# Where an index copy stands in a stream of indirect gathers, and what the gathers wait for

## The chip, the cores and the metric

The kernel runs on 1 core of one Trainium2 chip. The metric is device time in microseconds (us). The kernel before takes 4603.98 us, the median of 3 runs (4602.0 to 4604.27).

## What is computed

One message-passing layer over a graph of 12,500 nodes and 400,000 edges, in float32. Each node has 64 scalars and 32 vectors of three axes (160 numbers). Cut to what matters:

```python
h_s = s @ lin1_ws * a * _inv(64)                       # per node
h_v = einsum('nci,cd->ndi', v, lin1_wv) * a * _inv(32)
hid = silu(edge_scalars @ fc_w1 * _inv(64))            # per edge
w1, w2, w3, w4, w5 = split(hid @ fc_w2 * _inv(64))     # 64, 64, 32, 32, 32 wide
es, ev = h_s[edge_src], h_v[edge_src]                  # the gather
mid_s = concat(w1*es*e0, w4*einsum('eci,ei->ec', ev, e1)*_inv(3))
mid_v = concat((w2*es)*e1, w3*ev*e0, w5*cross(ev, e1)*_inv(2))
agg = segment_sum(mid, edge_dst)                       # edges are sorted by edge_dst
out = layernorm(x + gate(x @ sc + agg @ lin2))
```

Here `_inv(d)` is one over the root of d, `a` is a number per node, and `e0`, `e1` are the four edge attributes. What the change touches is the gather: for every edge the row of 160 numbers of its source node, out of a table of 12,500 rows in HBM.

## The kernel before, in words

There are three blocks, one after the other. `setup_block` projects the nodes and stores the table `h_table`. `edge_block` goes over the edges. `node_block` applies the last linear layers, the gates and the layer norm. A barrier stands between two blocks.

In the edge block the edges are cut into 3128 tiles of 128, one edge per partition. Four tiles are a quad (782 quads), and two quads are a pair (391 pairs). A quad passes over the engines like this:

- **ACT** starts the load of the edge scalars, `es`, by the line 591.
- **PE** makes the hidden layer (`psx`, line 751), **ACT** its silu (`hid`, 597), **PE** the weights of the edges (`psw`, 760).
- **POOL** gathers the source rows into `rows`, one indirect DMA for each tile, so four for a quad (line 556). The list of row numbers of a tile is a column of `idx`. A small copy on POOL (line 546) fills eight columns of `idx`, one pair, from `src_cols`.
- **DVE** multiplies weights and rows into `prod` (lines 480, 490, 491), and makes the two masks `sel` (677) and `shifts` (686).
- **PE** sums the edges of a tile by destination (`pst_e`, 769), **ACT** copies the sums (`tsum`, 612), **PE** places them in a window of nodes (`psg`, 779 and 781), **ACT** copies that out (`aggsb`, 607), and **SP** stores it.

`rows` and `idx` are rings of 8 quads (`RING`), that is of 4 pairs. `prod`, `psw` and the other tiles between the engines are double buffers. The order on each engine is the order in which the code is written; nothing is scheduled by a planner. The engines meet at counting semaphores. Those that matter here are `idx_ready` (index copies finished), `rows_loaded[u]` (gathers landed in ring slot u), `prod_ready` (quads whose products are done, so whose rows are no longer needed) and `tiles_summed` (quads whose tiles PE has summed).

POOL has one stream, `pair(I, v, ...)`, for the pair `v` of the turn `I` of the ring. A wait is followed by a `sem_inc` on a semaphore that nobody waits for (`order_seen`); it is handled by POOL's sequencer and is not in the rows as busy time. The first 4 pairs are unrolled, then a hardware loop (`Fori`) has 4 pairs in its body, and 3 pairs close the block.

Of the kernel before, what the change touches and what calls it, by code (L numbers as in the profile page):

```python
# [12 lines left out]
ds = bass.ds  # L13
# [15 lines left out]
QT = 4  # L29
# [4 lines left out]
RING = 8  # L34
ROUNDS = QUADS // RING
REST = QUADS - ROUNDS * RING
# [362 lines left out]
def edge_block(nc, io, m):  # L399

    with ExitStack() as ctx:
        def sb(name, shape, dt=F32):
            return ctx.enter_context(nc.sbuf_tensor(name, shape, dt))

        def sem(name):
            return ctx.enter_context(nc.semaphore(name))
# [3 lines left out]
        idx = sb("idx", [P, RING * QT], I32)  # L410
        rows = sb("rows", [P, RING * QT, F])
# [24 lines left out]
        hid_ready = sem("hid_ready")  # L436
        w_ready = sem("w_ready")
        idx_ready = sem("idx_ready")
        order_seen = sem("order_seen")
        loads_seen = sem("loads_seen")  # L440
        rows_loaded = [sem(f"rows_loaded{u}") for u in range(RING)]
        hot_ready = sem("hot_ready")
        prod_ready = sem("prod_ready")
        shifts_ready = sem("shifts_ready")
        tiles_summed = sem("tiles_summed")
# [93 lines left out]
        @block.gpsimd  # L539
        def _(pool):  # L540
            miss = pool.value_load(m.misses[0:1, 0:1], min_val=0, max_val=CHECKS * P)

            def copy_indices(I, v):

                slots = slice(2 * QT * v, 2 * QT * v + 2 * QT)
                nc.gpsimd.tensor_copy(idx[:, slots], m.src[:, ds((I * RING + 2 * v) * QT, 2 * QT)]).then_inc(idx_ready, 1)  # L546

            def pair(I, v, following, early):

                if not early:  # L550
                    pool.wait_ge(tiles_summed, I * RING + 2 * v - 2)
                pool.wait_ge(idx_ready, RING // 2 * I + v + 1)
                pool.sem_inc(order_seen, 1)
                for j in range(2 * QT):
                    slot = 2 * QT * v + j
                    nc.gpsimd.indirect_dma_start(  # L556
                        out=rows[:, slot, :], out_offset=None, in_=m.h,
                        in_offset=bass.IndirectOffsetOnAxis(ap=idx[:, slot:slot + 1], axis=0)).then_inc(rows_loaded[slot // QT], 16)
                    if following and j == QT - 1:
                        last = v == RING // 2 - 1  # L560
                        copy_indices(I + 1 if last else I, 0 if last else v + 1)

            with pool.If(miss == 0):
                copy_indices(0, 0)
                for v in range(RING // 2):
                    pair(0, v, True, v < 2)
                with pool.Fori(1, ROUNDS) as I:
                    for v in range(RING // 2):
                        pair(I, v, True, False)
                for v in range(REST // 2):  # L570
                    pair(ROUNDS, v, v < REST // 2 - 1, False)
            with pool.Else():
                with pool.Fori(0, TILES) as t:
                    pool.wait_ge(g_idx, t + 1)
                    pool.sem_inc(g_seen, 1)
                    nc.gpsimd.indirect_dma_start(
                        out=rows[:, 0, :], out_offset=None, in_=m.h,
                        in_offset=bass.IndirectOffsetOnAxis(ap=idx[:, 0:1], axis=0)).then_inc(g_rows, 16)
                    pool.wait_ge(g_copy, t + 1)
                    pool.sem_inc(g_seen, 1)  # L580
                    nc.gpsimd.indirect_dma_start(
                        out=m.agg, out_offset=bass.IndirectOffsetOnAxis(ap=row[:, 0:1], axis=0),
                        in_=gsum[:], in_offset=None, compute_op=ALU.add).then_inc(g_added, 16)
# [503 lines left out]
def build(nc, io):  # L1087

    with ExitStack() as ctx:
# [26 lines left out]
        m.mv = sb("mv", [P, 3, 3 * V])  # L1116
        setup_block(nc, io, m)
        edge_block(nc, io, m)
        node_block(nc, io, m)

# [35 lines left out]
```

## Time and profile before

| | |
|---|---|
| median of 3 runs | 4603.98 us |
| the profiled execution's own time | 4602.0 us |
| its span, first to last instruction | 4600.2 us |
| mean granted TensorE clock | 0.994 |
| setup block, up to the first index copy of the edge block | 142.94 us |
| first to last gather of the edge block | 144.09 to 4143.35 us |
| start of the node block's first load | 4159.66 us |

A row of a timeline gives the start (us from the span's start), the duration (us), the engine, the line, the operation with the tile written and the tiles read, and in brackets how long the engine was idle before it and what ended that. "issue" means that the engine waited for nothing that the profile shows. The duration of an indirect DMA on POOL is the time in which POOL is occupied with it, not the time in which the rows travel.

### The profile page before, as it was taken

The page shows a single profiled execution, that of the slowest core. Times are in us where ns is not written, and L with a number is a line of the kernel's source. Part 1 is how long each engine was busy: PE and PEld are TensorE (multiplying, and loading weights), DVE is VectorE, ACT ScalarE, POOL GpSimd, SP SyncE. Part 2 cuts the span into 40 slices and gives each one's busy share as a digit, 9 for nine tenths or more (in the row PEclk, how much of TensorE's full clock was granted, in tenths as well). Part 3 has the DMA queues.
Part 4 walks back from the last instruction along what each step waited for, and adds up shares of the span by engine and source line. Part 5 has one row for each costly group of instructions (what it writes and reads, how often), then busy time and mean ns, then how long its engine had stood idle before and what let it go on. Part 6 is the DMA issues. An engine that isn't in the chain of part 4 may idle for free. (4 is left out here: it accounts for less than half of the span.)

```text
span 4600.2 us, 79932 instructions
## 1 busy us (share of the span) xinstructions
PE 4195.6 (91%) x17609; PEld 1941.0 (42%) x17609; DVE 2528.3 (55%) x7615; ACT 1771.1 (39%) x5088; POOL 3093.7 (67%) x3529
## 2 busy tenths in 40 slices
PE   8899999999999999999999999999999999998996
PEld 6433333333333333333333333333333333335774
DVE  3355555555555555555555555555555555554556
ACT  2344444444444444444444444444444444441221
POOL 0577777777777777777777777777777777770000
PEclk9999999999999999999999999999999999999998
DMA  5543434443434343343334444434344433433444
GB/s 151 161 107 105 107 105 107 105 107 105 107 105 107 105 107 106 106 105 107 106 106 107 105 107 105 107 105 107 105 107 105 107 106 106 107 103 109 125 130 129
DMA packets 431352, 506.88 MB, mean 110 GB/s; under 512 B 71411, under 2 KB 359568, under 8 KB 430948
## 3 DMA queue, kind: packets, MB, share of 16 engines
q0 software_dynamic: 150144, 256.45, 21.5%
q1 hardware_dynamic: 152658, 133.76, 10.9%
q10 hardware_dynamic: 128530, 116.45, 8.4%
q8 instruction: 7, 0.11, 0.0%
q14 instruction: 13, 0.11, 0.0%
HBM read 426.32 MB, written 80.06 MB: 110 GB/s over the span
## 5 line engine op out<-in xcount | busy, mean ns | idle before, releaser
L556 POOL DMA_INDIRECT rows<-h_table,idx x3128 | 3014.6, 964 | 907.8 <-issue 834.4
L480 DVE TENSOR_TENSOR prod<-psw,rows 128x384 f32<-128x384 f32 (+2 forms) x3128 | 1213.1, 450 | 1711.7 <-DMA rows<-h_table,idx 1681.2
L607 ACT ACTIVATE aggsb<-psg 32x160 f32<-32x160 f32 x3128 | 923.5, 295 | 2129.8 <-PE psg L781 2100.3
L760 PE MATMUL psw<-fc,hid 128*128 128x480 f32 x3128 | 1390.2, 567 | 0.0
L769 PE MATMUL pst_e<-prod,sel 128*32 128x448 f32 x6256 | 750.3, 551 | 313.2 <-DVE prod L491 312.6
L760 PEld LDWEIGHTS psw<-fc,hid 128*128 128x128 f32 x3128 | 595.4, 190 | 374.8 <-issue 334.1
L779 PE MATMUL psg<-tsum,shifts 128*128 128x448 f32 x1564 | 716.2, 540 | 1.3 <-ACT tsum L612 1.3
L781 PE MATMUL psg<-tsum,shifts 128*128 128x448 f32 x1562 | 715.3, 540 | 0.0
L751 PE MATMUL psx<-es,fc 128*128 128x256 f32 x1564 | 548.2, 432 | 19.1 <-DMA es<-in_esP 15.5
L769 PEld LDWEIGHTS pst_e<-prod,sel 128*32 128x32 f32 x6256 | 123.1, 108 | 877.3 <-DVE prod L491 870.1
L751 PEld LDWEIGHTS psx<-es,fc 128*128 128x128 f32 x1564 | 233.1, 188 | 591.7 <-issue 574.7
L612 ACT ACTIVATE tsum<-pst_e 128x448 f32<-128x448 f32 x782 | 425.5, 544 | 83.5 <-PE pst_e L769 39.5
L779 PEld LDWEIGHTS psg<-tsum,shifts 128*128 128x128 f32 x1564 | 297.0, 190 | 334.4 <-issue 331.5
L781 PEld LDWEIGHTS psg<-tsum,shifts 128*128 128x128 f32 x1562 | 297.1, 190 | 290.7 <-issue 290.7
L597 ACT ACTIVATE hid<-psx 128x256 f32<-128x256 f32 x782 | 300.3, 384 | 145.7 <-PE psx L751 98.9
L686 DVE TENSOR_TENSOR shifts<-shift,tile_offset 128x256 f32<-128x256 f32 x782 | 324.9, 415 | 0.0
L490 DVE TENSOR_TENSOR prod<-psw,rows 128x256 f32<-128x256 f32 x782 | 324.1, 414 | 0.0
L491 DVE TENSOR_TENSOR prod<-psw,rows 128x256 f32<-128x256 f32 x782 | 323.8, 414 | 0.0
L677 DVE TENSOR_TENSOR sel<-hot,e_cols 128x128 f32<-128x128 f32 x782 | 231.4, 296 | 52.9
L919 PE MATMUL pst<-ident,nag 128*32 128x128 f32 (+2 forms) x1764 | 186.8, 286 | 18.9 <-DMA nxv<-in_xT 18.6
L546 POOL COPY idx<-src_cols 128x8 int32 (+1 forms) x391 | 78.2, 200 | 142.2 <-issue 141.0
L919 PEld LDWEIGHTS pst<-ident,nag 128*32 128x32 f32 (+2 forms) x1764 | 120.5, 126 | 71.6 <-issue 23.0
(103 smaller groups left out, 1195.6 us busy)
## 6 DMA issues: line engine op xcount, KB each, us to landing
es<-in_esP ACTq DMA_DIRECT2D x782, 128.0 KB, 2.7
agg_table<-aggsb SPq DMA_DIRECT2D x782, 80.0 KB
rows<-h_table,idx POOLq DMA_INDIRECT x3128, 2.7
nag<-agg_table SPq DMA_DIRECT2D x24, 1280.0 KB, 6.2
h_table<-hrow ACTq DMA_DIRECT2D x24, 320.0 KB, 3.7
nxr<-in_x SPq DMA_DIRECT2D x24, 320.0 KB, 6.7
out<-y SPq DMA_DIRECT2D x24, 320.0 KB
e_cols<-in_e4T ACTq DMA_DIRECT2D x8, 686.0 KB, 9.7
```

Of the source, the lines that this page charges most:

```text
L480: return nc.vector.tensor_tensor(out, w_part, ev, ALU.mult)
L490: nc.vector.tensor_tensor(w2, w[:, :, 0:S].rearrange(halves, c=V), vec[:, :, 0:S].rearrange(halves, c=V), ALU.mult)
L491: return nc.vector.tensor_tensor(out[:, :, V * B1A:V * B1A + S], w[:, :, S + 3 * V:WN], vec[:, :, 0:S], ALU.mult)
L556: nc.gpsimd.indirect_dma_start(out=rows[:, slot, :], out_offset=None, in_=m.h, in_offset=bass.IndirectOffsetOnAxis(ap=idx[:, slot:slot + 1 ...
L607: ins = nc.scalar.activation(aggsb[r, b, :], picked(psg[r, :], k), ACT.Copy)
L612: nc.scalar.activation(tsum[:, b, :], pst[b][:, 0:PW], ACT.Copy).then_inc(tsum_copied, 1)
L686: nc.vector.tensor_tensor(shifts[:, b, :, :, :].rearrange("p h k n -> p h (k n)"), m.shift[:].rearrange("p k n -> p (k n)").unsqueeze(1).t ...
L751: nc.tensor.matmul(psx[:, b, 0:CH], m.fc1[:], es[:, b, :], start=True, stop=True).then_inc(hid_summed, 1)
L760: ins = nc.tensor.matmul(both[:, 0:256 + WN], hid[:, b, P * c:P * c + P], m.fc2[:], start=True, stop=True)
L769: ins = nc.tensor.matmul(pst[b][W * j:W * j + W, 0:PW], sel[:, b, j, :, :], prod[:, b, j, :], start=True, stop=True, tile_position=(0, W * j))
L779: ins = nc.tensor.matmul(psg[:, 0:PW], shifts[:, b, 0, :, :], tsum[:, b, :], start=True, stop=not before)
L781: ins = nc.tensor.matmul(psg[:, 0:PW], shifts[:, b, 1, :, :], tsum[:, 1 - b, :], start=False, stop=True)
```

## The change

The index copy moves. Before, the copy for the next pair stands in the middle of a pair's eight gathers, behind the fourth. After it, each pair begins with its own index copy, and its eight gathers follow in one piece. The wait for `idx_ready`, which the first gather of a pair always had, is thus a wait for the copy that stands directly ahead of it on the same engine.

The wait that guards the ring changes too. Before, the gathers of the pair that begins with quad q wait until PE has summed q - 2 quads (`tiles_summed`), from the third pair on. After it, they wait until DVE has made the products of q - 6 quads (`prod_ready`), from the fifth pair on, and the index copy stands behind this wait.

```diff
-            def copy_indices(I, v):
-
-                slots = slice(2 * QT * v, 2 * QT * v + 2 * QT)
-                nc.gpsimd.tensor_copy(idx[:, slots], m.src[:, ds((I * RING + 2 * v) * QT, 2 * QT)]).then_inc(idx_ready, 1)
-
-            def pair(I, v, following, early):
-
-                if not early:
-                    pool.wait_ge(tiles_summed, I * RING + 2 * v - 2)
+            def pair(I, v, free):
+
+                q = I * RING + 2 * v
+                if free:
+                    pool.wait_ge(prod_ready, q + 2 - RING)
+                    pool.sem_inc(prod_seen, 1)
+                nc.gpsimd.tensor_copy(idx[:, 2 * QT * v:2 * QT * v + 2 * QT], m.src[:, ds(q * QT, 2 * QT)]).then_inc(idx_ready, 1)
                 pool.wait_ge(idx_ready, RING // 2 * I + v + 1)
-                pool.sem_inc(order_seen, 1)
-                for j in range(2 * QT):
-                    slot = 2 * QT * v + j
+                pool.sem_inc(prod_seen, 1)
+                for j in range(2 * QT * v, 2 * QT * v + 2 * QT):
                     nc.gpsimd.indirect_dma_start(
...
-                    if following and j == QT - 1:
-                        last = v == RING // 2 - 1
-                        copy_indices(I + 1 if last else I, 0 if last else v + 1)
 
             with pool.If(miss == 0):
-                copy_indices(0, 0)
                 for v in range(RING // 2):
-                    pair(0, v, True, v < 2)
+                    pair(0, v, False)
                 with pool.Fori(1, ROUNDS) as I:
                     for v in range(RING // 2):
-                        pair(I, v, True, False)
+                        pair(I, v, True)
                 for v in range(REST // 2):
-                    pair(ROUNDS, v, v < REST // 2 - 1, False)
+                    pair(ROUNDS, v, True)
```

The other engines have the same instructions in the same order as before; the lines behind the changed function move up by 7, and the gathers go from line 556 to 553, the copy from 546 to 549.

POOL's instructions in the loop of the edge block, one pair and the beginning of the next, before. The wait in brackets belongs to the instruction at whose row it stands, and `x3` counts equal neighbours.

```order
L552 REGISTER_ALU [waits tiles_summed]
L556 DMA rows<-h_table,idx 128x160 [waits idx_ready]
L556 DMA rows<-h_table,idx 128x160 x3
L546 ISA
L546 COPY idx<-src_cols 128x8
L556 DMA rows<-h_table,idx 128x160 x4
L552 REGISTER_ALU [waits tiles_summed]
```

The same place in the changed kernel:

```order
L547 REGISTER_ALU
L549 ISA [waits prod_ready]
L549 COPY idx<-src_cols 128x8
L550 REGISTER_ALU
L553 DMA rows<-h_table,idx 128x160 [waits idx_ready]
L553 DMA rows<-h_table,idx 128x160 x7
L547 REGISTER_ALU
L549 ISA [waits prod_ready]
```

The copy has gone from four gathers ahead of the gather that waits for it to the place directly in front of it.

POOL's instructions at the start of the edge block, up to the third pair, before:

```order
L546 COPY idx<-src_cols 128x8
L556 DMA rows<-h_table,idx 128x160 [waits idx_ready]
L556 DMA rows<-h_table,idx 128x160 x3
L546 COPY idx<-src_cols 128x8
L556 DMA rows<-h_table,idx 128x160 x4
L556 DMA rows<-h_table,idx 128x160 [waits idx_ready]
L556 DMA rows<-h_table,idx 128x160 x3
L546 COPY idx<-src_cols 128x8
L556 DMA rows<-h_table,idx 128x160 x4
L556 DMA rows<-h_table,idx 128x160 [waits tiles_summed,idx_ready]
```

And in the changed kernel:

```order
L549 COPY idx<-src_cols 128x8
L553 DMA rows<-h_table,idx 128x160 [waits idx_ready]
L553 DMA rows<-h_table,idx 128x160 x7
L549 COPY idx<-src_cols 128x8
L553 DMA rows<-h_table,idx 128x160 [waits idx_ready]
L553 DMA rows<-h_table,idx 128x160 x7
L549 COPY idx<-src_cols 128x8
L553 DMA rows<-h_table,idx 128x160 [waits idx_ready]
```

The third pair no longer waits for `tiles_summed`, and from the second pair on each copy stands at its pair's head.

## Rows read from the trace of the kernel before

**Rows 1.** The page: busy us of the engines, share of the span, instructions.

```profile
PE 4195.6 (91%) x17609; PEld 1941.0 (42%) x17609; DVE 2528.3 (55%) x7615; ACT 1771.1 (39%) x5088; POOL 3093.7 (67%) x3529
```

**Rows 2.** Waits of all engines: engine, line, releaser; us in total, times, longest.

```profile
DVE prod L480 <- DMA rows<-h_table,idx: 1681.2, 775, 4.1
...
POOL rows L556 <- issue: 834.4, 2743, 0.3
...
PE pst_e L769 <- DVE prod L491: 312.6, 765, 3.4
...
POOL rows L556 <- PE pst_e L769: 10.2, 2, 9.9
```

**Rows 3.** Timeline of POOL in mid stage, one pair from copy to copy.

```profile
2005.32 1.16 POOL L556 DMA_INDIRECT rows<-h_table,idx  x1 [0.30 <-issue]
2006.48 0.20 POOL L546 COPY idx<-src_cols 128x8 int32 x1
2006.84 0.97 POOL L556 DMA_INDIRECT rows<-h_table,idx  x1 [0.16 <-POOL idx L546]
2008.12 0.95 POOL L556 DMA_INDIRECT rows<-h_table,idx  x1 [0.30 <-issue]
...
2011.87 0.95 POOL L556 DMA_INDIRECT rows<-h_table,idx  x1 [0.30 <-issue]
...
2016.69 0.20 POOL L546 COPY idx<-src_cols 128x8 int32 x1
```

**Rows 4.** Timeline of DVE and PE in the same stretch.

```profile
2008.16 1.55 DVE L480 TENSOR_TENSOR prod<-psw,rows 128x384 f32<-128x384 f32 x4 [1.94 <-DMA rows<-h_table,idx]
2010.43 0.96 PE L769 MATMUL pst_e<-prod,sel 128*32 128x448 f32 x8 [0.35 <-DVE prod L491]
```

**Rows 5.** Timeline of the edge block's first 35 us: POOL, PE and ACT.

```profile
142.94 0.19 POOL L546 COPY idx<-src_cols 128x8 int32<-128x8 int32 x1 [140.98 <-issue]
144.09 1.14 POOL L556 DMA_INDIRECT rows<-h_table,idx  x1 [0.96 <-POOL idx L546]
145.53 0.95 POOL L556 DMA_INDIRECT rows<-h_table,idx  x1 [0.30 <-issue]
...
148.03 0.94 POOL L556 DMA_INDIRECT rows<-h_table,idx  x1 [0.30 <-issue]
148.98 0.20 POOL L546 COPY idx<-src_cols 128x8 int32<-128x8 int32 x1
149.34 0.97 POOL L556 DMA_INDIRECT rows<-h_table,idx  x1 [0.16 <-POOL idx L546]
...
150.61 0.95 POOL L556 DMA_INDIRECT rows<-h_table,idx  x1 [0.31 <-issue]
...
172.15 0.96 PE L769 MATMUL pst_e<-prod,sel 128*32 128x448 f32 x8
...
173.50 0.54 ACT L612 ACTIVATE tsum<-pst_e 128x448 f32<-128x448 f32 x1
...
173.98 0.95 POOL L556 DMA_INDIRECT rows<-h_table,idx  x1 [9.86 <-PE pst_e L769]
...
176.79 0.96 PE L769 MATMUL pst_e<-prod,sel 128*32 128x448 f32 x8
```

**Rows 6.** Timeline of POOL: the fourth index copy, the last, and the last gather.

```profile
178.75 0.21 POOL L546 COPY idx<-src_cols 128x8 int32<-128x8 int32 x1
...
4129.05 0.20 POOL L546 COPY idx<-src_cols 128x8 int32<-128x8 int32 x1
...
4143.35 1.01 POOL L556 DMA_INDIRECT rows<-h_table,idx  x1 [0.30 <-issue]
```

**Rows 7.** Timeline in mid stage: a longer gather and DVE beside it.

```profile
2035.81 0.42 DVE L686 TENSOR_TENSOR shifts<-shift,tile_offset 128x256 f32<-128x256 f32 x1
...
2035.99 1.05 POOL L556 DMA_INDIRECT rows<-h_table,idx  x1 [0.30 <-issue]
2036.14 0.22 DVE L663 TENSOR_TENSOR hot<-win,dst_in_window 128x64 f32<-128x64 f32 x1
2036.50 0.29 DVE L677 TENSOR_TENSOR sel<-hot,e_cols 128x128 f32<-128x128 f32 x1
```

**Rows 8.** Timeline of PE at the end of the edge block.

```profile
4150.10 0.96 PE L769 MATMUL pst_e<-prod,sel 128*32 128x448 f32 x8 [3.44 <-DVE prod L491]
...
4153.13 1.70 PE L781 MATMUL psg<-tsum,shifts 128*128 128x448 f32 x2
```

**Rows 9.** Windows: stretch, its us, busy us of each engine, granted clock, DMA share, GB/s.

```profile
188.50:4143.50 3955.00, 3645.22 (x13958) 1530.89 (x13960) 2222.38 (x6590) 1633.99 (x4653) 3064.29 (x3488) 1.00 0.40 106
4143.50:4160.00 16.50, 6.57 (x24) 1.81 (x16) 3.02 (x10) 3.67 (x11) 0.86 (x1) 0.86 0.16 25
4160.00:4600.20 440.20, 385.90 (x3136) 296.71 (x3136) 240.76 (x884) 87.44 (x296) 0.00 (x0) 0.94 0.42 128
```

More of the change, by code:

```diff
@@ L438, in edge_block @@
         idx_ready = sem("idx_ready")
-        order_seen = sem("order_seen")
+        prod_seen = sem("prod_seen")
         loads_seen = sem("loads_seen")
@@ L541, in _ @@
             miss = pool.value_load(m.misses[0:1, 0:1], min_val=0, max_val=CHECKS * P)
-            def copy_indices(I, v):
-                slots = slice(2 * QT * v, 2 * QT * v + 2 * QT)
-                nc.gpsimd.tensor_copy(idx[:, slots], m.src[:, ds((I * RING + 2 * v) * QT, 2 * QT)]).then_inc(idx_ready, 1)
-            def pair(I, v, following, early):
-                if not early:
-                    pool.wait_ge(tiles_summed, I * RING + 2 * v - 2)
+            def pair(I, v, free):
[4 more added lines that the diff above has]
+                nc.gpsimd.tensor_copy(idx[:, 2 * QT * v:2 * QT * v + 2 * QT], m.src[:, ds(q * QT, 2 * QT)]).then_inc(idx_ready, 1)
                 pool.wait_ge(idx_ready, RING // 2 * I + v + 1)
-                pool.sem_inc(order_seen, 1)
-                for j in range(2 * QT):
-                    slot = 2 * QT * v + j
+                pool.sem_inc(prod_seen, 1)
+                for j in range(2 * QT * v, 2 * QT * v + 2 * QT):
                     nc.gpsimd.indirect_dma_start(
-                        out=rows[:, slot, :], out_offset=None, in_=m.h,
-                        in_offset=bass.IndirectOffsetOnAxis(ap=idx[:, slot:slot + 1], axis=0)).then_inc(rows_loaded[slot // QT], 16)
-                    if following and j == QT - 1:
-                        last = v == RING // 2 - 1
-                        copy_indices(I + 1 if last else I, 0 if last else v + 1)
+                        out=rows[:, j, :], out_offset=None, in_=m.h,
+                        in_offset=bass.IndirectOffsetOnAxis(ap=idx[:, j:j + 1], axis=0)).then_inc(rows_loaded[j // QT], 16)
             with pool.If(miss == 0):
-                copy_indices(0, 0)
                 for v in range(RING // 2):
-                    pair(0, v, True, v < 2)
+                    pair(0, v, False)
                 with pool.Fori(1, ROUNDS) as I:
                     for v in range(RING // 2):
-                        pair(I, v, True, False)
+                        pair(I, v, True)
                 for v in range(REST // 2):
-                    pair(ROUNDS, v, v < REST // 2 - 1, False)
+                    pair(ROUNDS, v, True)
             with pool.Else():
```

## The prediction, made before the changed kernel ran

> **What bounds the kernel now.** I read the page first, and it misleads. It shows PE busy for 91% of the span and POOL for 67% [rows 1], so PE looks like the engine that counts. The waits say otherwise [rows 2]: PE waits 765 times for DVE's products, 312.6 us in all, and DVE waits 775 times for the gathered rows, 1681.2 us in all. Both counts are close to the 782 quads. So nearly every quad goes the same way: rows late, products late, PE late. The timeline of DVE and PE shows one case: DVE starts on a quad 1.94 us after it could, when its rows land, and PE then stands for 0.35 us [rows 4].
>
> The question is then what makes the rows late, and the timeline of POOL answers it. In mid stage the gathers follow each other from start to start in 1.25 us (2006.84 to 2011.87 is four steps, the first of them, behind the index copy, 1.28), and POOL's idle time of 0.30 us between two is "issue", with no releaser [rows 3]. It waited for a semaphore of PE only twice in the whole run, once for 9.86 us near the start [rows 2, 5]. POOL is thus never held up by a buffer: 0.95 us of work and 0.30 us between two gathers are one fixed step, and the stage is as long as the sum of POOL's steps. From the fourth index copy at 178.75 to the last, the 391st, at 4129.05 there are 387 pairs [rows 6]: 10.21 us a pair, 5.10 us a quad. PE can do better. With products at hand it went from one quad's sums to the next in 176.79 - 172.15 = 4.64 us [rows 5]. It has about 0.46 us to spare in a quad, and it only follows.
>
> **What the change does to POOL, part by part.** Since POOL's stream is the path, each microsecond added to a pair counts, 390 times (the first pair already begins with its own copy).
>
> *The copy in mid pair goes.* Gather start to gather start across it is 149.34 - 148.03 = 1.31 us, and the next step is 1.27 us [rows 5]; two plain steps are 2.50. So the copy costs 0.08 us there, though it lasts 0.20: it runs where the 0.30 us between two gathers would be. Then 1.31 + 1.27 + 6 x 1.25 = 10.08 us, and the measured pair is 10.21. The missing 0.13 us is in the gather that is longer than the rest, 1.16 or 1.05 us for 0.95 [rows 3, 7], while DVE works on its masks.
>
> *The copy at the head of the pair comes.* The gather behind it must now wait for its completion. From the start of a pair's last gather to the start of the copy it stays 0.95 us (148.03 to 148.98), and the copy takes 0.20. Then comes a gap g until the first gather starts, then the step of 1.27 us, and six of 1.25. With the 0.13 us of DVE the pair is 0.95 + 0.20 + g + 1.27 + 7.50 + 0.13 = 10.05 + g. Before, g was 0.16, so a pair grows by g - 0.16 us.
>
> *What g is.* Two rows tell. The edge block's first pair has exactly the new order, a copy and then the gather that waits for it: the gap is 0.96 us [rows 5]. That gather is also the first of the program and takes 1.14 us where others take 0.95, so part of the gap may belong to a first time. The other row is the third pair, where the gather waited for PE: the matmuls end at 172.15 + 0.96 = 173.11 and the gather starts at 173.98, 0.87 us later, and it takes the usual 0.95 us [rows 5]. ACT, which waited for the same matmuls, starts at 173.50, so if the release was as late as that, POOL needed 0.48 us. These are the bounds: 0.48 and 0.96, and below them 0.16, a wait that costs nothing. I take 0.87: it is measured on a warm engine at the same instruction with the same kind of wait. Then a pair grows by 0.71 us, and 390 pairs by 277 us. The second `sem_inc` and the register steps of a pair I cost at nothing: they stand ahead of the copy or beside it, and the sequencer has the eight gathers' time to get to them. If that cover is missing at the loop's end, one pair in four gets a few tenths more, at most 98 x 0.3 = 29 us.
>
> *Who else is late.* Behind the waiting gather stand the pair's seven others, then the next copy. DVE waits for their rows, PE for DVE. A quad then takes 10.92 / 2 = 5.46 us. No other engine gets more work, so nothing hides the bubble.
>
> *The ring's wait changes.* The old wait never bound in mid stage. The pair whose first gather is at 2011.87 needed the sums up to three quads back, and PE's sum of the quad before last had started at 2010.43 [rows 3, 4]. The new one needs products of a quad seven back, older still. What it frees is the start: the stall of 9.86 us becomes 0.30, a gain of 9.56 us [rows 5]. As POOL sets the end, all of it counts once.
>
> *DVE beside the gathers.* In [rows 7] three DVE instructions of together 0.93 us run across one gather and its gap, and the gather takes 1.05 us for 0.95. DVE follows the landing of rows, so it keeps its place relative to the gathers, and I keep the 0.13 us; between 0 and twice as much it is 51 us either way. The Trainium skill's page "SBUF — State Buffer" (section Who interferes with whom) has a rule against such an overlap: a DVE instruction with two inputs in SBUF contends with a GpSimd instruction that reads SBUF, and whoever comes first has the shared port for its whole instruction. By that rule the gather of [rows 7] could be held for up to the whole 0.93 us, and a shift of phase could cost much more than 51 us; the trace has 0.10 us there, so here the rule does not hold in that strength, and the sum goes without it.
>
> *The rest.* The setup ahead of 142.94 us and the 440.20 us from 4160 on [rows 9] have no gathers and stay, as do the 16 us from the last gather to there.
>
> *The sum.* 277 - 10 = +267 us. The profiled execution took 4602.0 us, 2 us under the median of 3 runs; so 4869 us against it, and 4871 us against the median 4603.98. That is the predicted time, 5.8% slower.
>
> **The rivals.**
>
> *The wait costs nothing (g stays near 0.16).* It would take a completion that is seen while the sequencer has the gather ready. For it speaks the short gap behind a mid-pair copy; but that gather had no wait left, since its indices were copied five gathers earlier or more. Then only the start counts: 4604 - 10 = 4594 us, just faster than before.
>
> *PE is the bound, and the freer ring helps.* The 91% speaks for it. If POOL could run ahead and rows were never late, PE's 312.6 us of waiting would go: 4604 - 313 = 4291 us. Against it stands that POOL waits for nothing, so permission to run further ahead gives it nothing.
>
> *Each first gather is also as slow as the program's first.* The step from 144.09 to 145.53 is 1.44 us, 0.17 above the 1.27 I use. With g = 0.96 the pair grows by 0.80 + 0.17 = 0.97 us: 378 - 10 = +368, or 4972 us. For it: the instructions are in the same order there. Against: 0.95 us behind the wait at 173.98.
>
> *PE's clock falls.* After a wait of 3.44 us two matmuls took 1.70 us [rows 8] where they take 0.92, as in the window with a granted clock of 0.86 [rows 9], in part at 1.2 in place of 2.4 GHz. If the longer waits held it at the lower level, a quad would need about 1.8 x 4.64 = 8.4 us, and 782 x (8.4 - 5.1) = 2580 us would be added: 7180 us. Against: the added wait is under 1 us for each pair, and the granted clock was 1.00 through the stage with waits in nearly every quad.
>
> **How the numbers follow.** My forecast with g between 0.48 and 0.96 has 0.77, the slow first gather 0.12, the lower clock 0.02, the free wait 0.04, PE as the bound 0.02, and 0.03 stay for a g between 0.16 and 0.2. About 0.2%, 9 us, is what a measurement can tell from no change. With g = 0.48 it is 390 x 0.32 - 10 = +115 us, 4719 us; with 0.96, +302 us, 4906 us; with the slow first gather too, 4972 us. The two ends of the forecast are not equally near: 0.48 leans on ACT's start, which itself comes after the release. I cut the low end at g = 0.55 (390 x 0.39 - 10 = +142, 4746 us), and go up to the slow first gather, 4975 us. All of that is slower. Faster holds the free wait and PE as the bound, 0.06; within 0.2% the small rest, 0.03; slower 0.91.
>
> **What the new profile would show.** Step one is right if a pair on POOL is 10.9 us long, with a gap near 0.87 us between the index copy and the first gather, and the copy starting right at the end of the gather before it. Step two is right if the third pair's stall is gone and the fifth pair's wait finds its products done. DVE's wait for rows should grow by roughly 270 us and PE's wait for products from 313 to some 580 us, with the granted clock still at 1.00 and the last gather near 4410 us. I am wrong if the gap is 0.3 us or less, if POOL's gathers do not start back to back otherwise, or if the pair grows where no copy stands.

## The result, and the profile after

The changed kernel takes 4876.77 us, the median of 4 runs (4875.2 to 4877.79), against 4604.12 us before: a ratio of 1.0592, 95% interval 1.058 to 1.0604. The predicted time was 4871 us.

The head of the page of the changed kernel, the engines' busy time, and its groups for the gather and for the products' first line (busy us, mean ns of one, idle time before them):

```profile
span 4865.1 us, 80511 instructions
...
PE 4238.8 (87%) x17609; PEld 1960.6 (40%) x17609; DVE 2525.6 (52%) x7615; ACT 1760.2 (36%) x5088; POOL 3066.4 (63%) x3529
...
L553 POOL DMA_INDIRECT rows<-h_table,idx x3128 | 2987.5, 955 | 1201.2 <-issue 881.0
L480 DVE TENSOR_TENSOR prod<-psw,rows 128x384 f32<-128x384 f32 (+2 forms) x3128 | 1213.4, 450 | 1981.3 <-DMA rows<-h_table,idx 1918.5
```

The profiled execution took 4866.93 us, 10 us less than the median of the four timed runs. Sums over its rows are therefore held against 4602.0 us, the profiled execution of before: +265 us.

Every engine's share of the span fell [rows 1], POOL's too, from 67% to 63%, although POOL is what the kernel waits for. The busy share of an engine that sets the pace goes down when what is added is waiting. Its waits show what was added. The waits of the changed kernel (engine, line, releaser; us in total, times, longest):

```profile
DVE prod L480 <- DMA rows<-h_table,idx: 1918.5, 759, 4.5
...
POOL rows L553 <- issue: 881.0, 2735, 1.7
PE pst_e L762 <- DVE prod L491: 537.1, 664, 3.5
...
POOL rows L553 <- POOL idx L549: 319.7, 391, 1.0
```

Against [rows 2], DVE waits 237 us longer for rows and PE 224 us longer for products. POOL now waits for its own index copy, 391 times and 0.82 us each. The same wait before:

```profile
POOL rows L556 <- POOL idx L546: 63.3, 383, 1.0
```

And one number was not in the prediction: the longest "issue" gap ahead of a gather is 1.7 us, where it was 0.3.

The timeline of POOL in the changed kernel, from its first copy to the first gather of the second pair:

```profile
141.75 0.19 POOL L549 COPY idx<-src_cols 128x8 int32<-128x8 int32 x1 [139.78 <-issue]
142.89 1.14 POOL L553 DMA_INDIRECT rows<-h_table,idx  x1 [0.95 <-POOL idx L549]
...
151.84 0.94 POOL L553 DMA_INDIRECT rows<-h_table,idx  x1 [0.30 <-issue]
152.78 0.21 POOL L549 COPY idx<-src_cols 128x8 int32<-128x8 int32 x1
153.79 0.97 POOL L553 DMA_INDIRECT rows<-h_table,idx  x1 [0.81 <-POOL idx L549]
```

The copy starts the moment the last gather ends, and the gather behind it 0.81 us after the copy. The first pair has 0.95 us and a gather of 1.14 us, as in [rows 5]; the second has neither. So the row of the first pair was indeed that of a first time.

The long gap, by the same timeline in mid stage with the rows of PE and DVE that follow from it:

```profile
2094.63 0.20 POOL L549 COPY idx<-src_cols 128x8 int32 x1
2095.65 0.97 POOL L553 DMA_INDIRECT rows<-h_table,idx  x1 [0.81 <-POOL idx L549]
2098.28 0.94 POOL L553 DMA_INDIRECT rows<-h_table,idx  x1 [1.67 <-issue]
...
2103.89 1.55 DVE L480 TENSOR_TENSOR prod<-psw,rows 128x384 f32<-128x384 f32 x4 [4.40 <-DMA rows<-h_table,idx]
...
2106.16 1.49 PE L762 MATMUL pst_e<-prod,sel 128*32 128x448 f32 x8 [2.81 <-DVE prod L491]
2107.57 1.22 PE L744 MATMUL psx<-es,fc 128*128 128x256 f32 x2
```

The second gather of the pair starts 1.37 us late. Going through the timeline of the whole stage there are 35 such pauses, each exactly 88 gathers (11 pairs) behind the last, all at the second gather behind an index copy. Each passes on to DVE and PE: here PE stands for 2.81 us (2.73 to 2.93 at the 35), and its next matmuls are slow, 1.22 us for the usual 0.70. The windows around it (us, busy us by engine, granted clock, DMA share, GB/s):

```profile
2080.00:2098.00 18.00, 15.57 (x59) 6.49 (x57) 10.09 (x30) 6.33 (x18) 11.93 (x15) 1.00 0.38 106
...
2100.00:2110.00 10.00, 7.19 (x22) 3.05 (x21) 4.32 (x13) 2.71 (x8) 7.31 (x9) 0.83 0.35 93
```

The granted clock is 0.83 in the 10 us that hold the wait, that is the lower of its two levels (1.2 GHz) for a part of them. In steps of 2 us it is 1.00 up to the end of the wait, 0.61 and 0.53 in the two steps behind it, then 1.00 again. The sums after that start 4.64 us apart. Not every pause brings this: the clock fell behind 25 of the 35, and behind the other 10 it stayed at 1.00 after waits of the same length. It costs nothing here, since PE has that time to spare.

**Where the 265 us are**, all from the two profiled executions. The gap behind each copy: 319.7 us now; before, 63.3 us and 1 us that the list puts down to "issue"; +255 us. The pauses: 35 x 1.37 = +48 us. The gathers' own time, 3128 of 955 ns for 964: -27 us. The stall of the third pair: -10 us. The edge block begins 1 us earlier. Sum +265, measured +265.

### The profile page after: what moved, and what is told of

Same layout as the page of the kernel before. It is cut to its first block and busy times, and to the rows that moved or that the text cites. A ratio compares the mean times of both kernels' runs of the same rounds, so it can differ in the third digit from the quotient of the medians.

```text
span 4865.1 us, 80511 instructions
## 1 busy us (share of the span) xinstructions
PE 4238.8 (87%) x17609; PEld 1960.6 (40%) x17609; DVE 2525.6 (52%) x7615; ACT 1760.2 (36%) x5088; POOL 3066.4 (63%) x3529
## 5 line engine op out<-in xcount | busy, mean ns | idle before, releaser
L480 DVE TENSOR_TENSOR prod<-psw,rows 128x384 f32<-128x384 f32 (+2 forms) x3128 | 1213.4, 450 | 1981.3 <-DMA rows<-h_table,idx 1918.5
L753 PE MATMUL psw<-fc,hid 128*128 128x480 f32 x3128 | 1418.2, 577 | 0.0
L762 PE MATMUL pst_e<-prod,sel 128*32 128x448 f32 x6256 | 761.1, 559 | 537.3 <-DVE prod L491 537.1
L753 PEld LDWEIGHTS psw<-fc,hid 128*128 128x128 f32 x3128 | 607.5, 194 | 388.1 <-issue 344.7
L744 PE MATMUL psx<-es,fc 128*128 128x256 f32 x1564 | 559.0, 440 | 18.6 <-DMA es<-in_esP 15.0
```

The costliest lines, as they stand in the source:

```text
L480: return nc.vector.tensor_tensor(out, w_part, ev, ALU.mult)
L744: nc.tensor.matmul(psx[:, b, 0:CH], m.fc1[:], es[:, b, :], start=True, stop=True).then_inc(hid_summed, 1)
L753: ins = nc.tensor.matmul(both[:, 0:256 + WN], hid[:, b, P * c:P * c + P], m.fc2[:], start=True, stop=True)
L762: ins = nc.tensor.matmul(pst[b][W * j:W * j + W, 0:PW], sel[:, b, j, :, :], prod[:, b, j, :], start=True, stop=True, tile_position=(0, W * j))
```

## The experiments

My theory was: POOL's stream is the path; the whole loss stands behind the wait for the engine's own copy; the new ring wait costs nothing and gives the start back. What was open was the pauses and why the gathers had become shorter. Times are medians. Where I give a gather's mean by its place in the pair, it is the mean over some 380 pairs of the profile's POOL rows; a gather undisturbed takes 0.947 us, and 0.970 right behind a copy.

### The copies back in mid pair, the new ring wait kept

```diff
-                if free:
-                    pool.wait_ge(prod_ready, q + 2 - RING)
-                    pool.sem_inc(prod_seen, 1)
-                nc.gpsimd.tensor_copy(idx[:, 2 * QT * v:2 * QT * v + 2 * QT], m.src[:, ds(q * QT, 2 * QT)]).then_inc(idx_ready, 1)
                 pool.wait_ge(idx_ready, RING // 2 * I + v + 1)
...
+                    if following and j == 2 * QT * v + 3:
+                        last = v == RING // 2 - 1
+                        copy_indices(I + 1 if last else I, 0 if last else v + 1, free or last)
```

Here `copy_indices` holds the four lines that went, the wait on `prod_ready` and the copy.

> The changed kernel with the index copies back in the middle of the pair (behind the fourth gather) and the new wait on the products kept, now ahead of the copy. My theory (the copy directly ahead of the gather that waits for it costs 0.66 us a pair and the pause of 1.67 us in every 11th pair, the freed start gives 9.6 us): the pair on POOL falls back to 10.2 us, the pauses are gone, time about 4604 - 10 = 4594 us. The rival, that the new wait or its extra semaphore step is what costs: the time stays near 4877 us.

4590.57 us, against 4601.09 us for the kernel before on the same chip: ratio 0.9975 (0.9965 to 0.9985). POOL's waits in this kernel:

```profile
POOL rows L556 <- issue: 833.4, 2736, 0.3
...
POOL rows L556 <- POOL idx L549: 64.6, 391, 1.0
```

The pair is 10.21 us, no pause is left, and the freed start is worth the 10 us that it was put at. So the ring wait is free, and the position of the copy carries the whole loss.

### The kernel before with only the copy moved to the head

```diff
                 if not early:
                     pool.wait_ge(tiles_summed, q - 2)
+                    pool.sem_inc(order_seen, 1)
+                nc.gpsimd.tensor_copy(idx[:, 2 * QT * v:2 * QT * v + 2 * QT], m.src[:, ds(q * QT, 2 * QT)]).then_inc(idx_ready, 1)
                 pool.wait_ge(idx_ready, RING // 2 * I + v + 1)
...
-                    if following and j == QT - 1:
-                        last = v == RING // 2 - 1
-                        copy_indices(I + 1 if last else I, 0 if last else v + 1)
```

> The kernel before with only the index copy moved to the head of its pair; the gathers still wait for tiles_summed, from the third pair on. My theory: the whole loss is here, and the stall of 9.6 us at the start stays, so 4877 + 10 = 4887 us, with a gap of 0.82 us behind each copy and 35 pauses of 1.67 us. The rival that the new ring wait is the cause gives about 4604 us. If the pauses of 1.67 us belong to the wait on the products, they are absent and the time is about 4839 us.

4884.35 us, ratio 1.0613 (1.0595 to 1.063). The POOL timeline of this kernel has the old stall ahead of the third pair's copy, then the new gap:

```profile
172.43 0.19 POOL L549 COPY idx<-src_cols 128x8 int32<-128x8 int32 x1 [8.64 <-PE pst_e L762]
173.43 0.97 POOL L553 DMA_INDIRECT rows<-h_table,idx  x1 [0.81 <-POOL idx L549]
```

It also has 35 pauses, at the same pairs (15, 26, 37, ...) as the changed kernel. They do not belong to the wait on the products. One half of the change alone makes the loss, the other half alone the gain.

### The copy at the head, but for the next pair

```diff
+                if following:
+                    last = v == RING // 2 - 1
+                    copy_indices(I + 1 if last else I, 0 if last else v + 1, free or last)
                 pool.wait_ge(idx_ready, RING // 2 * I + v + 1)
```

> The index copy stands where the changed kernel has it, at the head of a pair and between the same two gathers, but it is the copy for the next pair, so that the gather behind it waits for a copy made eight gathers ago. If the wait for the engine's own last instruction is the cost, the gap behind the copy is 0.16 us, the pauses are hidden, and the time is that of the kernel with the copy in mid pair, 4591 us. If the place of the copy at the pair's boundary costs (beside the loop's branch and the ring wait), it stays above 4700 us.

4584.3 us, ratio 0.9958 (0.9942 to 0.9975). The instructions stand as in the changed kernel, copy between the eighth and the first gather, and the POOL timeline reads:

```profile
2006.18 1.13 POOL L559 DMA_INDIRECT rows<-h_table,idx  x1 [0.30 <-issue]
2007.31 0.20 POOL L549 COPY idx<-src_cols 128x8 int32 x1
2007.67 0.97 POOL L559 DMA_INDIRECT rows<-h_table,idx  x1 [0.16 <-POOL idx L549]
```

0.16 us in place of 0.81, and no pause. This is the cleanest pair of runs: same place, only which copy the gather waits for differs, and it is worth 292 us.

### One gather between the copy and the wait

The copy stands behind the seventh gather of a pair (`j == 2 * QT * v + 6`), all else as with the copies in mid pair.

> The changed kernel with the index copy behind the seventh of the eight gathers, so that one gather stands between a copy and the gather that waits for it. If what costs is only the way from the copy's completion to the next gather's start (0.82 us), one gather of 1.25 us hides it: about 4594 us. If the sequencer needs a queue of several gathers ahead of it to hide the pauses of 1.67 us in every 11th pair, some of their 48 us stay: up to 4642 us. If only a lead as long as the queue helps (four or five gathers), the time stays above 4700 us.

4628.21 us, ratio 1.0055 (1.0038 to 1.0072): by its time the second of the three answers, that some of the pauses' 48 us stay. The gap of 0.81 us is hidden, but two things stay. First, all 35 pauses are still there, 88 gathers apart and at the same pairs, with gaps of 0.94 to 1.17 us for 1.67:

```profile
397.76 0.20 POOL L549 COPY idx<-src_cols 128x8 int32 x1
398.12 0.97 POOL L556 DMA_INDIRECT rows<-h_table,idx  x1 [0.16 <-POOL idx L549]
399.40 0.94 POOL L556 DMA_INDIRECT rows<-h_table,idx  x1 [0.30 <-issue]
401.41 0.95 POOL L556 DMA_INDIRECT rows<-h_table,idx  x1 [1.06 <-issue]
```

Together they are 27 us beyond the usual 0.30. Second, the copies are slower here, 245 ns on average for 199, 18 us in all. It is 70 of the 391 that are slow, with 0.35 to 0.50 us. This kernel's trace has each of them beside a `shifts` mask on DVE that starts at almost the same time, and each ends 0.03 to 0.06 us behind the end of that mask:

```profile
624.96 0.49 POOL L549 COPY idx<-src_cols 128x8 int32 x1
...
625.00 0.42 DVE L686 TENSOR_TENSOR shifts<-shift,tile_offset 128x256 f32<-128x256 f32 x1
```

So a slow copy waited for the mask; where the copy starts a little earlier it takes 0.20 us and the mask up to 0.47 for 0.41. The profiled executions of this kernel and of the one with the copies in mid pair differ by 45 us (4637.89 and 4593.05), about the sum of the two. The median, 4628.21, lies 10 us below the profiled execution; how these terms are there is not known.

### A copy for every quad

```diff
-                nc.gpsimd.tensor_copy(idx[:, 2 * QT * v:2 * QT * v + 2 * QT], m.src[:, ds(q * QT, 2 * QT)]).then_inc(idx_ready, 1)
-                pool.wait_ge(idx_ready, RING // 2 * I + v + 1)
+                nc.gpsimd.tensor_copy(idx[:, QT * u:QT * u + QT], m.src[:, ds(q * QT, QT)]).then_inc(idx_ready, 1)
+                pool.wait_ge(idx_ready, q + 1)
                 pool.sem_inc(prod_seen, 1)
-                for j in range(2 * QT * v, 2 * QT * v + 2 * QT):
+                for j in range(QT * u, QT * u + QT):
```

> The changed kernel with twice as many index copies, each half as wide: one at the head of every quad, directly ahead of the four gathers, the first of which waits for it. Counted from the changed kernel's rows, a quad is 0.95 + 0.20 + 0.81 + 1.27 + 2 x 1.25 + 0.06 = 5.79 us, against 5.46, so 782 x 0.33 = 260 us more: 5137 us. If the cost belonged to the number of indices copied and not to the number of waits, the time would stay at 4877 us. The pauses of 1.67 us: if they are tied to a count of gathers they stay 88 gathers apart; if they are tied to what the sequencer goes through, they come closer together, since a pair has more instructions now.

5151.69 us, ratio 1.1199 (1.1182 to 1.1216), 15 us above the sum. POOL's waits in this kernel:

```profile
POOL rows L553 <- issue: 760.6, 2340, 1.7
POOL rows L553 <- POOL idx L549: 636.0, 782, 1.0
```

782 waits of 0.81 us: twice the waits, twice their cost, for the same indices copied in total. The pauses are 35 again and 88 gathers apart, though 22 copies now lie between two.

### One more sequencer step behind every gather

```diff
                         in_offset=bass.IndirectOffsetOnAxis(ap=idx[:, j:j + 1], axis=0)).then_inc(rows_loaded[j // QT], 16)
+                    pool.sem_inc(prod_seen, 1)
```

> The changed kernel with one more sequencer step, an increment of a semaphore that nobody waits for, behind every gather. The step is hidden behind the gathers, so each pair stays at 10.9 us. It tells what the pauses of 1.67 us hang on: tied to a count of gathers (or of descriptors, or to a clock of some 120 us), they stay 11 pairs apart and the time at 4877 us; tied to the number of instructions that the sequencer goes through (some 13 a pair now, 21 then), they come about every 7th pair, 55 of them, and the time grows by 20 x 1.37 = 27 us, to 4904 us.

4876.61 us, the changed kernel's time. 35 pauses, 88 gathers apart, 0.09 us longer:

```profile
294.55 0.97 POOL L553 DMA_INDIRECT rows<-h_table,idx  x1 [0.81 <-POOL idx L549]
297.28 0.95 POOL L553 DMA_INDIRECT rows<-h_table,idx  x1 [1.76 <-issue]
```

So they do not hang on the number of instructions that the sequencer passes. Nor on time: 11 pairs are 120 us in the changed kernel and 128 us with a copy for every quad.

### Four more gathers ahead of the first pair

```diff
             with pool.If(miss == 0):
+                nc.gpsimd.tensor_copy(first[:], m.src[:, 0:QT]).then_inc(first_ready, 1)
+                pool.wait_ge(first_ready, 1)
+                pool.sem_inc(prod_seen, 1)
+                for j in range(QT):
+                    nc.gpsimd.indirect_dma_start(
+                        out=extra[:, j, :], out_offset=None, in_=m.h,
+                        in_offset=bass.IndirectOffsetOnAxis(ap=first[:, j:j + 1], axis=0)).then_inc(extra_loaded, 16)
                 for v in range(RING // 2):
                     pair(0, v, False)
```

> The changed kernel with four gathers more ahead of the first pair, into a tile that nobody reads (about 5 us more work, with their own index copy and wait some 6 us). The pauses of 1.67 us came every 88 gathers in three kernels, at each the second gather behind a wait. With four more gathers ahead they fall on the sixth gather of a pair. If a pause is a step of the sequencer that is hidden when the engine has gathers queued, it is gone or shorter there: 4877 + 6 - 48 = 4835 us. If the pause is in the engine itself or tied to the place behind a wait, 35 pauses of 1.67 us stay, 4883 us.

4877.22 us, ratio 1.0594 (1.0576 to 1.0611). The expectation of 4835 us fell. There are 35 pauses, and they have not stayed at their number in the stream of gathers. They moved by four, with the pairs, and stand at the second gather behind the wait as before:

```profile
300.32 0.97 POOL L557 DMA_INDIRECT rows<-h_table,idx  x1 [0.81 <-POOL idx L553]
302.96 0.94 POOL L557 DMA_INDIRECT rows<-h_table,idx  x1 [1.67 <-issue]
```

So a pause doesn't fall on a fixed gather of the stream. A count of gathers is not ruled out by this. Suppose that it runs out at one gather and that its pause shows only at the next second gather behind a wait. The first pause stands at the 114th gather in the changed kernel, where the last such place before it is the 106th; at the 114th with a copy for every quad, where it is the 110th; and here at the 118th, where it is the 110th. A count that runs out between the 111th and the 114th gather, and every 88 from there, fits all of them. That the time isn't 6 us longer lies within the intervals of the two ratios (1.0576 to 1.0611 here, 1.058 to 1.0604 for the changed kernel), which are 11 to 16 us wide.

### The copies on DVE, and on ACT

```diff
                 all_products(prod[:, b, :, :], psw[b], vec, QT).then_inc(prod_ready, 1)
+                if ahead and b == 1:
+                    nc.vector.tensor_copy(idx[:, QT * (u - 1):QT * (u + 1)],
+                                          m.src[:, ds((q - 1 + RING) * QT, 2 * QT)]).then_inc(idx_ready, 1)
...
```

> The changed kernel with no index copy on POOL at all: DVE makes the copy for a pair four pairs ahead, behind the products that free its slots, and POOL only gathers. My theory (POOL's stream is the path): the copy's 0.08 us a pair goes too, so 4594 - 31 = 4563 us, and the pair is 10.1 us. If POOL were not the path, or if the copy costs DVE what it saved POOL, the time is 4594 us or more. Faster than both kernels in the first case.

4598.68 us, ratio 0.9996 (0.9986 to 1.0005): no gain over before, and 8 us more than with the copies on POOL in mid pair. POOL has no copy any more and no gap longer than 0.32 us in the loop, yet its pair is 10.22 us. The gathers have grown to 973 ns on average:

```profile
L552 POOL DMA_INDIRECT rows<-h_table,idx x3128 | 3042.1, 973 | 1094.1 <-issue 952.0
```

The fourth gather of a pair has a mean of 1.096 us for 1.040 before. The timeline shows such a gather behind DVE's copy and beside its masks:

```profile
2004.85 0.16 DVE L677 COPY idx<-src_cols 128x8 int32 x1
2004.92 0.42 DVE L681 TENSOR_TENSOR shifts<-shift,tile_offset 128x256 f32<-128x256 f32 x1
...
2005.11 1.04 POOL L552 DMA_INDIRECT rows<-h_table,idx  x1 [0.30 <-issue]
2005.26 0.22 DVE L655 TENSOR_TENSOR hot<-win,dst_in_window 128x64 f32<-128x64 f32 x1
```

So I moved the copies on to ACT. Its loop is written out for four turns, so that the ring's slot is fixed:

```diff
                 copy_tiles(q, b)
+                if ring is not None and b == 1:
+                    nc.scalar.activation(idx[:, 2 * QT * ring:2 * QT * ring + 2 * QT],
+                                         m.src[:, ds((q - 1 + RING) * QT, 2 * QT)], ACT.Copy).then_inc(idx_ready, 1)
...
```

> As the kernel with the index copies on DVE, but ACT makes them, behind its copy of the tile sums, four pairs ahead. On DVE the copy moved the masks onto the gathers, and the fourth gather of a pair grew from 1.04 to 1.10 us, which ate what POOL had won. ACT leaves DVE's order as in the kernel before, so the fourth gather should be 1.04 us again, the pair 10.12 us and the time 4591 - 30 = 4561 us. If the gathers grow for another reason (any copy on another engine), it stays near 4598 us.

4581.62 us, ratio 0.9956 (0.9943 to 0.997). Faster than both kernels, but 20 us short of the sum. The gathers take 968 ns on average:

```profile
L552 POOL DMA_INDIRECT rows<-h_table,idx x3128 | 3027.4, 968 | 1094.3 <-issue 952.0
```

The fourth fell to 1.03 us, but the eighth grew from 0.98 to 1.03. The pair is 10.18 us for 10.21: of the 0.08 us that the copy had cost on POOL, 0.03 are won. The rest is in the longer gathers; that DVE's masks fall on them differently now is read from the timeline and not tested in this kernel.

### Without DVE's masks

```diff
-                nc.vector.tensor_tensor(
-                    hot[:, u // 2 % 2, :, :], m.win[:, 0:W8].unsqueeze(1).to_broadcast([P, 2 * QT, W8]),
...
+                dve.sem_inc(hot_ready, 1)
...
-                nc.vector.tensor_tensor(
-                    sel[:, b, :, :, :], hot[:, u // 2 % 2, QT * b:QT * b + QT, :].unsqueeze(2).to_broadcast([P, QT, K4, W8]),
...
-                nc.vector.tensor_tensor(
-                    shifts[:, b, :, :, :].rearrange("p h k n -> p h (k n)"),
...
+                dve.sem_inc(shifts_ready, 1)
...
```

In the part that is not shown `sel` and `shifts` are set to zero once. Without the masks the output is not the layer's.

> The kernel with the copies in mid pair and the new ring wait, without DVE's masks: the instructions that make hot, sel and shifts are left out in the edge block, and the masks are zeros, so the output is not the reference's. It tells whether these instructions make the fourth and the eighth gather of a pair longer (1.04 and 0.98 us for 0.95). If so, all gathers take 0.95 us, the pair loses 0.12 us and the time falls from 4591 to about 4545 us. If the long gathers come from something else (the transfers, PE), both stay and so does the time.

4546.66 us, ratio 0.9883 (0.9868 to 0.9898). All gathers of a pair have a mean of 0.947 or 0.948 us, but for 0.970 behind the copy, and the pair is 10.09 us: the sum 1.31 + 1.27 + 6 x 1.25 = 10.08 of the prediction. The 0.12 us a pair are the masks' doing. DVE's products run beside the gathers here as before and lengthen none.

```profile
L556 POOL DMA_INDIRECT rows<-h_table,idx x3128 | 2967.2, 949 | 899.0 <-issue 834.0
```

## Why the prediction was near, and which of its steps failed

**POOL's stream is the path, and PE's 91% means nothing here: right.** The change added 265 us to POOL, and the kernel grew by 265 us. The rival "PE is the bound" would have been seen in the copies in mid pair with the freer ring: 10 us gained, not 313.

**The gap g: right in kind, 0.05 us too large.** I took 0.87 us from the wait for PE; it is 0.81 to 0.82, 255 us in place of 277. The other bounds were further off: ACT's start (0.48) too low, the first pair (0.96) too high, and the first pair's slow gather did not repeat, so that rival is out. "The wait costs nothing" is out too.

**"The step of 1.27 us, and six of 1.25": the step that failed.** The sum had the gathers behind the first as fixed steps, and it put the sequencer at nothing, with at most 29 us at the loop's end. Nothing happens at the loop's end, but every 11th pair has a pause of 1.37 us at its second gather, 48 us in all. The sum has no term for it. One of the prediction's own signs of being wrong, that "POOL's gathers do not start back to back otherwise", thus came true 35 times. That the steps of the sequencer cost nothing holds by itself: eight more in a pair left the time as it was. The rows of before could not show the pause: with the copies ahead of their use it is absent (before, copies in mid pair, copy for the next pair), with one gather of lead it is partly hidden, and with no lead it is whole. What fits is that something on the way to the engine takes longer there, and that it is unseen as long as the engine has gathers queued, that is handed to it and not begun. That would also be why the longest "issue" gap in [rows 2] was 0.3 us; no run shows the queue itself. What causes the pause is open: it is not a count of instructions and not time. A count of gathers remains possible, if the pause may show a few gathers late. Loads of instructions don't explain it by number: the page has 7 and 13 packets on the two instruction queues for the whole run, before and after, and there are 35 pauses.

**"I keep the 0.13 us of DVE": off by 0.07 us.** In the changed kernel's profiled execution the excess was 0.05 us a pair (the eighth gather 0.998 us, the fourth 0.950), 27 us less. With the added gap DVE's masks may fall partly into it; that was not tested. In three other kernels with this gap (the copy alone moved, the sequencer steps, the four gathers) it was 0.06 to 0.07 us. This may be a part of the 10 us between the profiled execution and the median; no second execution of the changed kernel was profiled. The bound of 51 us held it.

**The total fell within 6 us because these errors cancel:** -22 for g, +48 for the pauses, -27 for DVE, against the profiled execution's +265 and my +267. The nearness of the total is luck in part.

**The start: right.** The stall is gone and is worth 10 us forth (copies in mid pair against before). Back, it is 8.64 us by the row of the stall in the kernel with the copy alone moved; the medians differ by 8 us there, which their intervals do not tell from nothing.

**The signs to look for.** A pair of 10.9 us: 10.92. Last gather near 4410: 4408.44. DVE's wait for rows should have grown by some 270 us: it grew by 237, and all idle time ahead of line 480, waits for PE included, by 270 (1711.7 to 1981.3). PE's wait for products some 580 us: 537.1; the other 43 us are in PE's busy time, which grew by 43 us with the slower matmuls. "The granted clock still at 1.00" was wrong: the mean went from 0.994 to 0.983. I had compared the added wait of an average pair with the 3.44 us of [rows 8], and not asked for the longest single one. At a pause it is 2.81 us, and that was enough for slow matmuls. The rival's mechanism is thus real, behind 25 of the 35 pauses, and its price was nil, as PE catches up.

**The port rule of "SBUF — State Buffer".** In the Trainium skill, its section "Who interferes with whom" has DVE instructions with two inputs in SBUF contend with a GpSimd instruction that reads SBUF; that one side holds the ports for its whole instruction, it says of DVE's two-port modes. The kernel without the masks, which are such instructions with two inputs, agrees in kind: they are what lengthens the gathers. On a gather the size stays far below a lock for the whole instruction: 0.12 us a pair, with 1.64 us of masks in a pair (two of 0.42, two of 0.29, one of 0.22). For the small index copy it is otherwise: the 70 slow copies of the kernel with one gather between last until their mask is over. The prediction's "here the rule does not hold in that strength" is thus right for the gathers and not for every instruction on POOL.

## What to carry to other kernels

When an engine's stream is the path, keep each wait at least a few instructions behind what it waits for, even if both are on the same engine. Directly behind a copy of 0.20 us the wait cost 0.65 us more each time, 255 us here, and 48 us of pauses came with it that do not show with four gathers or more between. One gather between hides the first and only a part of the second. Read the pace of such an engine from start to start of its instructions and not from its busy share, which falls as the kernel gets slower. The placement that won was the copy on ACT, or on POOL one pair ahead, each 0.4% faster than before. More than half of that is the freed start, which the kernel with the copies in mid pair has too (0.25%). What is left is 6 to 9 us, so look also at what the neighbours' instructions fall on.

## What the runs showed of the hardware that I had not expected

- A pause of 1.37 us, once in 88 indirect gathers, at the second gather behind a wait, in five kernels with the wait directly behind the copy, and of 0.64 to 0.87 us with one gather between; 0.3 us was the longest gap with four gathers or more between. Its cause is not settled.
- With the small index copy taken off POOL, the gathers there became longer, from 964 to 973 ns (copy on DVE, 160 ns) and 968 ns (on ACT). Over eight gathers that is 0.07 and 0.03 us a pair, against the 0.08 us that the copy on POOL had cost.
- PE's wait of 2.81 us was followed by matmuls of 1.22 us for 0.70 and a granted clock of 0.83 in that window, where waits of 0.4 us in every quad had left it at 1.00. Of 35 such waits (2.73 to 2.93 us) 25 were followed by a lower clock and 10 were not.
- An index copy of 0.20 us on POOL took 0.35 to 0.50 us in 70 cases, and each ended 0.03 to 0.06 us behind the end of DVE's `shifts` mask.
